# Sixteen-head attentions in groups of four: transposed second scores instead of transposed probabilities

**Profile.** How to read it: one execution, slowest core, us unless ns; L and a number is a source line. 1 busy time by engine, 2 the same in 40 slices (tenths; PEclk the granted TensorE clock), 3 DMA queues, 4 the chain that set the end, 5 groups by cost and what they waited for, 6 DMA issues and landing times. The chain is left out here.

```text
span 1683.5 us, 24024 instructions
## 1 busy us (share of the span) xinstructions
PE 1459.4 (87%) x7200; PEld 1028.0 (61%) x7201; DVE 753.9 (45%) x2333; ACT 609.6 (36%) x1932; POOL 200.7 (12%) x268
## 2 busy tenths in 40 slices
PE   7798887979879798886955999997899999999986
PEld 6667565666756667564633555554566777777764
DVE  2254453634536354362441111112567666666541
ACT  4253442524435244350311222221345444445431
POOL 1102102010110201101011000001311122111000
PEclk9899998999989999897557999998689999999998
DMA  4002011010101001010011111111112102210111
GB/s 160 13 7 70 7 44 31 21 48 6 50 25 44 25 6 62 6 44 13 1 58 55 41 41 41 40 42 52 38 29 82 64 25 88 84 47 25 60 60 66
DMA packets 37218, 72.36 MB, mean 43 GB/s; under 512 B 6834, under 2 KB 22066, under 8 KB 34866
## 3 DMA queue, kind: packets, MB, share of 16 engines
q1 hardware_dynamic: 33714, 62.33, 11.1%
q0 software_dynamic: 3456, 9.44, 1.7%
HBM read 57.07 MB, written 14.68 MB: 43 GB/s over the span
## 5 line engine op out<-in xcount | busy, mean ns | idle before, releaser
L710 ACT ACTIVATE s_probs<-bank,s_nmax 128x256 f32<-128x256 f32 x384 | 178.5, 470 | 200.6 <-DVE s_nmax L1354 200.5
L984 PE MATMUL bank<-s_ident,s_probs 128*128 128x128 f32 x1312 | 219.6, 294 | 21.5 <-ACT s_probs L710 11.1
L710 ACT ACTIVATE s_probs<-s_probs,s_nmax 128x256 f32<-128x256 f32 x272 | 136.0, 501 | 244.5 <-DVE s_nmax L1361 244.5
L984 PEld LDWEIGHTS bank<-s_ident,s_probs 128*128 128x128 f32 x1312 | 147.7, 146 | 120.2 <-issue 71.7
L1354 DVE TENSOR_REDUCE s_nmax<-bank 128x2 f32<-128x512 f32 x192 | 132.5, 690 | 159.3 <-PE bank L935 159.3
L1361 DVE CUSTOM_DVE_ANT_0 s_probs<-bank,s_mask 128x256 f32<-128x256 f32 x272 | 104.4, 421 | 154.5 <-PE bank L935 105.2
L935 PE MATMUL bank<-s_w,s_tT 128*128 x320 | 150.5, 614 | 13.1 <-issue 12.3
L935 PE MATMUL bank<-s_KTo,s_QTm 32*128 32x256 f32 x512 | 153.4, 421 | 2.0 <-DVE s_nmax L1361 2.0
L935 PE MATMUL bank<-s_KTe,s_QTm 32*128 32x256 f32 x512 | 153.0, 420 | 2.1 <-ACT s_QTm L907 1.0
L935 PEld LDWEIGHTS bank<-s_KTo,s_QTm 32*128 32x128 f32 x512 | 90.4, 196 | 47.9 <-issue 32.1
L935 PEld LDWEIGHTS bank<-s_KTe,s_QTm 32*128 32x128 f32 x512 | 89.6, 194 | 43.1 <-issue 25.3
(11 more groups left out here) (241 smaller groups left out, 2226.9 us busy)
## 6 DMA issues: line engine op xcount, KB each, us to landing
s_w<-in_w SPq DMA_DIRECT2D x24, 512.0 KB, 4.4
s_QT<-in_W SPq DMA_DIRECT2D x7, 1024.0 KB, 4.8
s_OT<-in_W SPq DMA_DIRECT2D x7, 1024.0 KB, 6.7
s_x<-rows_by_expert SPq DMA_DIRECT2D x40, 128.0 KB, 2.0
expert_out<-s_nT SPq DMA_DIRECT2D x40, 128.0 KB, 1.7
s_cT<-in_cT SPq DMA_DIRECT2D x16, 256.0 KB, 2.6
s_xT<-in_xT SPq DMA_DIRECT2D x8, 256.0 KB, 2.6
s_x<-in_x SPq DMA_DIRECT2D x8, 256.0 KB, 2.9
```

What stands on the lines that cost most here:

```text
L710: ins = a.activation(dst[:, t, :], src[:, t, :], ACT.Exp, bias=bias[:, t:t + 1], scale=scale, accum_out=acc(t))
L984: ins = pe.transpose(pt_ps[k % 2][:, m, t * P:(t + 1) * P], src[:, t, m * P:(m + 1) * P], ident[:])
```

**Timings so far.**

- measured time: 1683.68 us
- span of the profiled execution: 1683.5 us
- TensorE busy: 1459.4 us, 87%
- VectorE busy: 753.9 us, 45%
- ScalarE busy: 609.6 us, 36%
- 16-head stage of one layer 0 batch: 285.03 to 322.44, 37.4 us
- a layer 1 body, 1345.3 to 1402.0: 56.7 us: TensorE busy 56.15, VectorE 37.4, ScalarE 27.1, granted clock 1.00
- masked maximum of layer 1, one half of a head: 421 ns, and 82 ns to read the accumulator

**Computes.**

```python
# layer 0                                    # layer 1
scores = einsum('bqhd,bkhd->bhqk', q, k)*s   energy = where(mask == 0, -1e20, einsum('nqhd,nkhd->nhqk', q, k))
probs = softmax(scores, axis=-1)             attn = softmax(energy / sqrt(D), axis=3)
out = einsum('bhqk,bkhd->bqhd', probs, v)    out = einsum('nhqk,nkhd->nqhd', attn, v)
```

**Modification.** The 16 heads are handled in four groups ("quads") of four heads that lie on the four strips of 32 rows. For a quad, TensorE makes the scores of all four heads, strips taking turns, into four banks; VectorE takes the negated maxima and puts them in a tile, which TensorE transposes and VectorE adds to the spare rows of the transposed queries (keys have ones there). TensorE then makes the scores a second time, transposed (keys on partitions) and less their maximum, into the same four banks; ScalarE's exponentials of these go straight to the ring from which the sums are made. Values get a column of ones for each head, from which the sums of the exponentials come. Both 16-head stages have 26 steps instead of 21, and the work of `between` is spread over them anew.

```diff
+hs_ps = bank[0:4]
-ring0 = [probsT[i][:] for i in range(2)] + [OT[:, 2 * i:2 * i + 2, :] for i in range(4)]
-ring1 = [w1[:, i, :, 0:S] for i in range(6)]
+ring0 = ([probs[i][:] for i in range(2)] + [probsT[i][:] for i in range(2)]
+         + [OT[:, 2 * i:2 * i + 2, :] for i in range(4)])
+ring1 = [w1[:, i, :, 0:S] for i in range(8)]
+SCORE_AT = (0, 4, 9, 14)
+TURN_AT = (2, 6, 11, 16)
+SCORET_AT = (4, 9, 14, 19)
+SUM_AT = (8, 13, 18, 23)
+BACK_AT = (11, 16, 21, 25)
-UP_AT = (0, 1, 3, 4)
-DOWN_AT = (11, 13)
+UP_AT = (1, 3, 5, 7)
+DOWN_AT = (17, 20)
 # TensorE (`heads` is replaced)
+def score(H, b, q):
+    for p in range(2):
+        if q == 1:
+            pe.wait_ge(m_max, 2 * H.quad(b, 0) + (p + 1))
+        if q >= 2:
+            pe.wait_ge(m_exp, 2 * H.quad(b, q - 2) + (p + 1))
+    j, e = q // 2, q % 2
+    for t in range(T2):
+        for g in range(4):
+            r0 = 32 * g
+            ins = mm(hs_ps[g][:, t, :], H.Q[e][r0:r0 + 32, j, t * P:(t + 1) * P], H.K[e][r0:r0 + 32, j, :], 0, 1)
+            if t == T2 - 1 and g % 2 == 1:
+                ins.then_inc(m_score, 1)
+def turn_max(H, b, q):
+    pe.wait_ge(m_max, 2 * H.quad(b, q) + 2)
...
+        ins = pe.transpose(W.ps(i)[:, 0, t * P:(t + 1) * P], nmp[q % 2][:, t, :], ident[:])
+def scoreT(H, b, q):
+    for p in range(2):
+        pe.wait_ge(m_max, 2 * H.quad(b, min(q + 1, NQ - 1)) + (p + 1))
+    H.work.out(pe, b, H.turn_at(q))
+    j, e = q // 2, q % 2
+    for t in range(T2):
+        for g in range(4):
+            r0 = 32 * g
+            ins = mm(hs_ps[g][:, t, :], H.K[e][r0:r0 + 32, j, t * P:(t + 1) * P], QA[q % 2][r0:r0 + 32, :], 0, 1)
+            if t == T2 - 1 and g % 2 == 1:
+                ins.then_inc(m_scoreT, 1)
+def weighted(H, b, q):
+    W, i = H.work, H.sum_at(q)
+    pe.wait_ge(m_exp, 2 * H.quad(b, q) + 2)
...
+def head_steps(H, b, i, values):
+    if i in SCORE_AT:
+        score(H, b, SCORE_AT.index(i))
+    if i in SCORET_AT:
+        scoreT(H, b, SCORET_AT.index(i))
+    if i in TURN_AT:
+        turn_max(H, b, TURN_AT.index(i))
+    if i in BACK_AT:
+        turn_back(H, b, BACK_AT.index(i))
+    if i in SUM_AT:
...
+        weighted(H, b, SUM_AT.index(i))
 # layer 0: the next batch's projections between the steps
-if not last and i == 0:
+if not last and i == 1:
     proj(b + 1, 4)
-if not last and i == 1:
+if not last and i == 3:
     pe.wait_ge(cT_in, 16 * (b + 2))
     lin(FA(b + 1), b + 1, CTXW, cT, wx)
 # VectorE: maxima of two heads, then the queries plus the turned maxima
+def quad_max(q, p, one):
+    spare = HD * (1 - q % 2)
+    for g in (2 * p, 2 * p + 1):
+        ins = one(g, nmp[q % 2][:, :, 32 * g + spare:32 * g + spare + 1])
+    ins.then_inc(m_max, 1)
...
+        ins = v.tensor_tensor(QA[q % 2], W.ps(k)[:, 0, :], H.Q[q % 2][:, q // 2, :], ALU.add)
 # layer 0
+def one(g, to):
+    return v.tensor_reduce(to[:, :, 0], hs_ps[g][:], AX.X, ALU.max, negate=True)
 # layer 1
+def one(g, to):
+    for t in range(T2):
+        ins = v.tensor_tensor_reduce(junk[g][:, t, :], hs_ps[g][:, t, :], mask1[:], -1.0, BIG, ALU.add, ALU.min,
+                                     to[:, t, :])
+    return ins
 # ScalarE, layer 0
+def exp_pair(q, p):
+    for g in (2 * p, 2 * p + 1):
+        ins = a.activation(ring0[4 * (q % 2) + g], hs_ps[g][:], ACT.Exp)
+    return ins
 # ScalarE, layer 1
+            bias = mcol[:, bass.ds(b, 1), t:t + 1].rearrange("p b t -> p (b t)")
+            ins = a.activation(ring1[4 * (q % 2) + g][:, t, :], hs_ps[g][:, t, :], ACT.Exp, bias=bias)
```

More of the change, by code:

```diff
@@ L32 @@
 NEG1 = -1e20
-U_A = H0 + 1 + HM
-U_C = HM
+U_A = H0 + 1
+NQ = HM // 4
+VW = HD + 1
+STEPS = 26
 SQ0 = float(D) ** 0.5
@@ L246, in build @@
         consts = sem("consts")
+        POOL_CONSTS = 14
+        CONSTS = POOL_CONSTS + 11
+        v_ones = sem("v_ones")
         cv = sem("cv")
@@ L261, in build @@
         turned_sb = sem("turned_sb")
+        m_score = sem("m_score")
+        m_max = sem("m_max")
+        m_scoreT = sem("m_scoreT")
+        m_exp = sem("m_exp")
         x1_ok = sem("x1_ok")
@@ L354, in build, with __init__, quad, turn_at @@
         (ATTN0, X1T, XATT, N1T, QM, KM, VM) = range(8, 15)
-        HEADS0 = 15
-        WA = Work(W_BANK, w_filled, w_copied, (12, 11), (0, 0))
+        WA = Work(W_BANK, w_filled, w_copied, (12, 15), (0, 0))
+        class Heads:
+            def __init__(self, work, turn0, out0, quad0, Q, K, ring, OTq):
+                self.work, self.turn0, self.out0, self.quad0 = work, turn0, out0, quad0
+                self.Q, self.K, self.ring, self.OTq = Q, K, ring, OTq
+            def quad(self, b, q):
+                return NQ * b + (self.quad0 + q)
+            def turn_at(self, q):
+                return self.turn0 + 2 * q
+            def sum_at(self, q):
+                return self.out0 + 4 * q
+            def back_at(self, q):
+                return self.out0 + 4 * q + 2
         CTXW = 5
@@ L577, in _ @@
             g.iota(pidx[:], [[1, 1]], base=0, channel_multiplier=1, **big).then_inc(consts, 1)
-            g.wait_ge(const_in, 16 * 11)
+            for e in range(2):
+                g.memset(nmp[e][:], 0.0).then_inc(consts, 1)
+            g.wait_ge(const_in, 16 * 12)
             g.tensor_copy(lens[:], lens_i[:]).then_inc(len_ok, 1)
@@ L723, in copy_f, with head_steps @@
                 FA(b).copy(ins, i)
[L725 to L732, removed]
+            def head_steps(H, b, i, exp_pair):
+                if i in SCORET_AT:
+                    q = SCORET_AT.index(i)
+                    for p in range(2):
+                        a.wait_ge(m_scoreT, 2 * H.quad(b, q) + (p + 1))
+                        apart(a)
+                        exp_pair(q, p).then_inc(m_exp, 1)
+                if i in SUM_AT:
+                    q = SUM_AT.index(i)
+                    copy_half(H.work, b, H.sum_at(q), H.OTq[:, q % 2, :])
             def copy_half(W, b, i, dst):
@@ L873, in keys, with queries @@
                 for t in range(D2):
-                    a.activation(kFe[:, t, :], FC.ps(K1)[:, t, :], ACT.Identity, bias=bke[:, t:t + 1],
+                    a.activation(KTe[:, t, :], FC.ps(K1)[:, t, :], ACT.Identity, bias=bke[:, t:t + 1],
                                  scale=even[:, 0:1])
-                    ins = a.activation(kFo[:, t, :], FC.ps(K1)[:, t, :], ACT.Identity, bias=bko[:, t:t + 1],
+                    ins = a.activation(KTo[:, t, :], FC.ps(K1)[:, t, :], ACT.Identity, bias=bko[:, t:t + 1],
                                        scale=odd[:, 0:1])
                 FC.copy(ins, K1)
+            def queries(b):
+                FC.full(a, b, Q1)
+                for t in range(D2):
+                    a.activation(QTe[:, t, :], FC.ps(Q1)[:, t, :], ACT.Identity, bias=bqe[:, t:t + 1],
+                                 scale=evens[:, 0:1])
+                    ins = a.activation(QTo[:, t, :], FC.ps(Q1)[:, t, :], ACT.Identity, bias=bqo[:, t:t + 1],
+                                       scale=odds[:, 0:1])
+                FC.copy(ins, Q1)
             def between(b, i, begin, end, expert):
@@ L883, in between @@
                     ffn_up(b, UP_AT.index(i))
[L884 to L908, removed]
@@ L910, in body @@
-            def body(b, begin, heads, end, expert):
[L911 to L914, removed]
+                if end and i == 1:
+                    copy_w(FC, b, O1T, oT)
+                if begin and i == 5:
+                    FC.full(a, b, X3T)
+                    for t in range(D2):
+                        ins = a.activation(x3T[:, t, :], FC.ps(X3T)[:, t, :], ACT.Copy, scale=bvec[:, t:t + 1])
+                    FC.copy(ins, X3T)
@@ new lines, in between @@
+                if end and i == 12:
+                    FC.full(a, b, X5T)
+                    for t in range(D2):
+                        ins = a.activation(x5T[:, t, :], FC.ps(X5T)[:, t, :], ACT.Copy, accum_out=msum[:, t:t + 1])
+                    FC.copy(ins, X5T)
+                if begin and i == 17:
+                    copy_w(FC, b, X4T, x4T[:])
+                if begin and i == 22:
+                    keys(b)
+                if begin and i == 24:
+                    queries(b)
@@ L917, in body @@
                     between(b, i, begin, end, expert)
-            a.wait_ge(consts, 16)
+            a.wait_ge(consts, CONSTS + 1)
             keys(-1)
-            for i in (3, 9, 17):
+            for i in (5, 17, 24):
                 between(-1, i, True, False, False)
@@ L985, in turn_probs @@
                 ins.then_inc(turned, 1)
[L987 to L1012, removed]
-                                k = 4 * g + j
-                                ins = mm(W.ps(i0 + 2 * g)[32 * j:32 * j + 32, 0, :],
-                                         VmP[:, m, k * HD:k * HD + 32], ring[k % len(ring)][:, m, :], m, T2)
-                        W.fill(ins, i0 + 2 * g)
-                    if i >= 8 and i % 4 == 0:
-                        g = (i - 8) // 4
-                        W.out(pe, b, i0 + 2 * g)
```

(206 more changed lines are left out.)

218 lines of the change are left out of this document (90 added, 128 removed).

**Effect.** Slower: a run takes 3.1% more time than it did.

The changed kernel takes 1735.81 us (median of 4 runs, 1734.2 to 1736.71) where the kernel before took 1683.95 us beside it: a ratio of 1.0308, 95% interval 1.0293 to 1.0323. It is 52 us slower.

What follows compares the result with a forecast made beforehand. Layer 0's head stage was taken to be bound by waits among TensorE, VectorE and ScalarE, plus a slowed TensorE clock. 1684 + 28 (layer 0) + 8 (layer 1) = 1720 us; predicted 1715, between 1635 and 1790.

Steps and rivals of the forecast that it cites:

- TensorE's work is halved, since four row strips overlap: 16-head stages: four row strips assumed to overlap like column strips, a quad's eight scores taking about 1.05 us; TensorE's work halves.
- The engines take turns around four shared banks: Layer 0 head stage: scores and transposed scores share four banks, each waiting for the stage ahead; 35.8 us against 37.4.
- the ring: Layer 0, each quad: scores 1.05, maxima 2.6, transposed scores 1.05, exponentials 2.1, handoffs 0.4; 7.2 us, four times 28.8.
- The slow clock costs 5 us a batch in layer 0: Idle 2 to 3 us twice per ring puts some third of TensorE's 15 us there at half speed: plus 5.
- Layer 1 loses 8 us: Layer 1 bodies: 56.7 us before, 56 after, 57 to 58 with slow clock after waits; plus 8 over the bodies.
- The strongest way to the other side: Clock stays up in short gaps; layer 1 saves 4 us a body, layer 0 1.6: 1640 us; chance of faster 0.30.

**Why the prediction came out right in direction and too small in size.**

The forecast was 1715 us against 1684, with a range of 1635 to 1790; measured was 1735.8. (Its own terms add up to 1720.)

**The main cause.** The change halves TensorE's work in the 16-head stages but puts it into short groups of strip matmuls with waits between them, 1.2 to 2.7 us in layer 0 and 3 to 4 us in layer 1, and there the chip grants the lower clock. With useless full-size matmuls put into those waits in layer 0 alone, the same kernel took 1676.9 us instead of 1735.8; with them in both layers, 1642.1. That is more than the whole loss of 52 us. Not all of the 42 us by which 1642.1 lies below the old kernel is the change's own gain: 23 us are in the bodies of layer 1, but 17 are in the last head stage of layer 0, where the old kernel itself ran at the lower clock.

**"TensorE's work is halved, since four row strips overlap": right.** It was assumed from column strips and never seen for rows. Eight scores of four heads, made on four strips, took 1.15 us; the two of one head had taken 1.12, so that nearly four times the work is done in the time. Part of that is the start-up of so short a group: sixteen full-size instructions in a row take 3.70 us, 3.2 times as long as the sixteen on four strips. The Trainium skill, in TensorE: Matmul & The Clock Gate, Part 3 on packing small matmuls, tells of 3.07 times for four row strips with 512 columns, and the 3.2 here, with 256, is close to that. The order in the program did not matter: written head by head the group took 1.17 us and the kernel 1737.5.

**"The engines take turns around four shared banks (the ring: scores, maxima, transposed scores, exponentials); the stage at full clock takes 35.8 us against 37.4": right.** With the clock held up by useless matmuls the stage took 37.7 us. In three of the four groups of heads these ran 0.7, 0.7 and 0.4 us past the end of the exponentials, so that the bare ring would be near 36, an estimate. That the ring bounds the stage was shown apart from it: with each maximum taken twice (and the longer waits filled up too), 2.4 us more for each four heads, the kernel grew by 91 us, although VectorE had been busy for only 14 of 37.7 us. So of TensorE's 16 us less of work in a stage almost nothing is saved in layer 0, even at full clock.

**"The slow clock costs 5 us a batch in layer 0": the step that failed, in size.** The prediction took a third of the ring's TensorE work to run slow. In the trace it is more: four of the eight score groups take 2.09 instead of 1.15 us and a fifth 1.32, three of the four sums 1.9 instead of 1.07, and a granted clock of 0.71 over the stage means that the lower one held for 58% of it. The stage took 43.0 us, 5.6 more than before and some 7 more than the bare ring; and the clock stays down into the next batch, whose first scores took 2.07 instead of 1.13 us. From batch to batch it is 6.8 us, where 3.5 had been forecast, and 48.8 by the last batch instead of 28.

The forecast had a clock that falls after idle time and comes back with the next work. The row it was read from was one of full-size projections, 3.38 us for the first eight instructions and 1.89 for the next. The work of the ring did not bring the clock back so soon. Idle time is not the measure either: with useless matmuls on one strip of 32 rows in the waits TensorE was idle for 5.5 of 46.3 us and the clock 0.71; with full-size ones it was idle for 5.3 of 37.7 us and the clock 1.00. And in the last head stage of the old kernel (one-strip scores, transposes and sums in column strips) TensorE was busy for 43.0 of 43.0 us at 0.50. The Trainium skill says, in TensorE: Matmul & The Clock Gate, What's actually happening, that the gate is set by how busy the PE has been recently; by these traces, time in which the engine is occupied is not that measure.

**Not in the forecast: the last batch.** It took all eight head stages of layer 0 to be alike. In the old kernel the last one took 55.2 us instead of 37.4, and the changed kernel's 43.7 wins back 11.5 us there.

**"Layer 1 loses 8 us": near, but by two errors that cancel.** A body was put at 56 us at full clock and 57 to 58 with slow stretches. It took 58.2, against 56.7 before; with useless matmuls in its waits, at a clock of 1.00, it took 53.6. So at full clock it is at least 2.4 us shorter than forecast, and the slow clock costs some 4.6 us and not 1 to 2. From the first body to the last 10.6 us were lost.

**The strongest way to the other side,** a clock that stays up, 1640 us, did not happen by itself. When it was forced with useless matmuls in both layers, the time was 1642.1 us, but the agreement is luck: a layer 1 body gained 3.1 us where 4 were forecast, a layer 0 batch nothing where 1.6 were, and 17 us came from the old kernel's slow last stage, which the forecast did not have.

**What to carry to other kernels.**

Before cutting work on the engine whose clock follows its load, count what becomes of the gaps: a stage that is dense at full clock can lose to itself at half the work if that work comes in bursts with waits between them. When several engines hand over one set of buffers in turn, add up one round of the ring; busy shares say nothing of it. A clock loss can be told from a true wait by a cheap test: fill the wait with useless full-size matmuls and see whether the neighbours' durations fall. And read every repetition of a stage in the kernel before, not one: here seven of eight ran at full clock and the last did not.

**What the runs showed of the hardware.**

- Sixteen 32x256 float32 instructions on four row strips took 1.15 us, where four on one strip took 1.12 and sixteen full-size ones 3.70; it made no difference whether neighbouring instructions in the program lay on different strips (1.15 us) or on the same (1.17 us), or only two strips were named in turn (1.16 us). What orders them so was not found out.
- 32-row matmuls did not hold up TensorE's clock: as useless filler in the waits they left it at 0.71, with the engine idle for 5.5 of 46.3 us. With full-size matmuls there it was 1.00 with the engine idle for 5.3 of 37.7 us.
- Without any wait, 43.0 us of one-strip scores, transposes and sums ran at 0.50 in the last batch of the kernel before. The same work ran at 1.00 in the seven batches before it, where two full-size projections lay between the first heads. What tips it was not tried, nor which of its parts is to blame.
- Cutting the waits from 2.72 to 1.43 us, with the four heads handed over in two pairs, left the clock of the stage at 0.63 to 0.74, where it had been 0.71 to 0.74.
